# Self attention's output product in three passes of split operands, GpSimd's second norm ahead of its scatters, and the last rounds in another order

## The edit

The output product takes its operands in a high and a low part, in three passes. ScalarE makes the high part of the weight and GpSimd the low one, once; ScalarE's copy of `o` is now the high part, and VectorE subtracts it for the low one, between the two halves of the softmax preparation. GpSimd does the second norm of tile `r` before, not after, the scatters of tile `r - 2`. In the last round that has a new tile, the turn of `o`, the output product and the residual are moved ahead, and the matmuls that only keep TensorE busy are placed anew.

```diff
 # GpSimd, the rounds
+                if r == 0:
+                    pool.wait_ge(w_hi_ok, 4)
+                    pool.wait_ge(bf_full, 1)
+                    pool.tensor_tensor(wf_lo[:, :, :], w_f[:, :, :], fp(wf_hi[:, :, :]), ALU.subtract).then_inc(w_ok, 1)
...
                 if 0 <= r - 2 < G:
                     slots(r - 2)
-                    scatter(r - 2)
                 if 0 <= r < G:
                     rstd_2(r)
+                if 0 <= r - 2 < G:
+                    scatter(r - 2)
 # ScalarE
+            act.wait_ge(wf_in, 16)
+            nc.scalar.activation(wf_hi[:, :, :], w_f[:, :, :], ACT.Copy).then_inc(w_hi_ok, 1)
             for r in range(-2, G + 2):
...
                     copy_v(r + 1)
+                if r == G - 1:
+                    copy_ot(r)
                 if 0 <= r - 1 < G:
                     copy_xt2(r - 1)
                 if 1 <= r + 2 < G:
                     norm_1(r + 2)
-                if 0 <= r < G:
+                if 0 <= r < G - 1:
                     copy_ot(r)
 # VectorE; bias_max is parted into add_distance and top
+            def o_low(i):
+                dve.wait_ge(ot_ok, i + 1)
+                if i:
+                    dve.wait_ge(f_full, i)
+                else:
+                    dve.wait_ge(x_out, G * 16)
+                dve.tensor_tensor(o_lo[:, :, :].rearrange("p u t -> p (u t)"), ot_b[:, :],
+                                  fp(o_t[:, :, :]).rearrange("p u t -> p (u t)"), ALU.subtract).then_inc(ot_lo_ok, 1)
...
                 if 0 <= r + 1 < G:
-                    bias_max(r + 1, 0)
-                    bias_max(r + 1, 1)
+                    add_distance(r + 1, 0)
+                    top(r + 1, 0)
+                if 0 <= r < G:
+                    o_low(r)
+                if 0 <= r + 1 < G:
+                    add_distance(r + 1, 1)
+                if 1 <= r + 2 < G:
+                    xt_low(r + 2)
+                if 0 <= r + 1 < G:
+                    top(r + 1, 1)
...
-                if 1 <= r + 2 < G:
-                    xt_low(r + 2)
+                if r == G - 1:
+                    residual(r)
                 if 0 <= r - 1 < G:
                     choose(r - 1)
-                if 0 <= r < G:
+                if 0 <= r < G - 1:
                     residual(r)
 # TensorE
@@ turn_prob
-                        pe.wait_ge(ot_ok, i)
+                        pe.wait_ge(ot_lo_ok, i)
@@ out_project
                 for t in range(KC):
-                    for u in range(KC):
-                        mm = pe.matmul(f_b[:, t * D:(t + 1) * D], o_t[:, u, t * P:(t + 1) * P], w_f[:, u, :], start=(u == 0), stop=(u == KC - 1))
+                    for n, (a, b) in enumerate(PASSES):
+                        if a:
+                            pe.wait_ge(ot_lo_ok, i + 1)
+                        for u in range(KC):
+                            mm = pe.matmul(f_b[:, t * D:(t + 1) * D], (o_t, o_lo)[a][:, u, t * P:(t + 1) * P], (wf_hi, wf_lo)[b][:, u, :],
+                                           start=(n == u == 0), stop=(n == len(PASSES) - 1 and u == KC - 1))
@@ the rounds
+                if r == G:
+                    keep_busy(pe, q_b, ident, 2)
                 if r == G + 1:
                     keep_busy(pe, q_b, ident, 1)
                 if 0 <= r - 2 < G:
                     count(r - 2)
-                if r == G:
-                    keep_busy(pe, q_b, ident, 4)
...
                     mix(r, 1)
+                if r == G - 1:
+                    keep_busy(pe, q_b, ident, 2)
+                    turn_o(r)
                 if 0 <= r - 1 < G:
                     turn_2(r - 1)
+                if r == G - 1:
+                    out_project(r)
                 if 0 <= r + 1 < G:
                     scores(r + 1)
-                if 0 <= r < G:
+                if 0 <= r < G - 1:
                     turn_o(r)
...
-                if 0 <= r < G:
+                if 0 <= r < G - 1:
                     out_project(r)
```

More of the change, by code:

```diff
@@ L879, with self_attention @@
 SKIP = float(4 * EXPERTS * CAP)
-def self_attention(nc, ins, scratch, w_expert, we_in, ident, out, w_raw, w_hi, w_lo, w_f, xt_lo, upto_r, ones, q_t, bv_wide, xt_lo_ok, w_hi_ok, w_ok, x1, xn, xt, w_r, bq, bk, bv, mask, bf, alibi, upto, rank, token,
+def self_attention(nc, ins, scratch, w_expert, we_in, ident, out, w_raw, w_hi, w_lo, w_f, wf_hi, wf_lo, o_lo, xt_lo, upto_r, ones, q_t, bv_wide, xt_lo_ok, w_hi_ok, w_ok, x1, xn, xt, w_r, bq, bk, bv, mask, bf, alibi, upto, rank, token,
                    stats, mv, rstd, shift, bk_mask, xg, x_out, q_scaled, bk_ok, wkv_in, wq_in, wf_in, small_in, late_in, x_in, aggr_ok, var_ok, rstd_ok, shift_ok, xn_ok, xt_full, xt_ok):
@@ L908, in self_attention @@
         o_sb = sb("o_sb", [P, KC, D])
-        o_t = sb("o_t", [P, KC, GT])
+        o_t = sb("o_t", [P, KC, GT], F32R)
         x2 = sb("x2_tile", [P, KC, D])
@@ L958, in self_attention @@
             sem(n) for n in ("xt2_full", "xt2_ok", "l_full", "logit_ok", "lexp_ok", "picked", "onehot_ok"))
-        n_full, place_ok, taken_ok, own_place, late, slot_ok, gate_set = (
-            sem(n) for n in ("n_full", "place_ok", "taken_ok", "own_place", "late", "slot_ok", "gate_set"))
+        n_full, place_ok, ot_lo_ok, own_place, late, slot_ok, gate_set = (
+            sem(n) for n in ("n_full", "place_ok", "ot_lo_ok", "own_place", "late", "slot_ok", "gate_set"))
         sent = [sem(f"sent{s}") for s in range(RB)]
@@ L1246, in spread_k, with add_distance @@
                                          in1=mask[:, :].unsqueeze(2).broadcast_to(wide), op0=ALU.add, op1=ALU.mult).then_inc(k_ok[0], 1)
-            def bias_max(i, j):
+            def add_distance(i, j):
                 wide = [P, KC, HS // 2 * SQ]
@@ L1254, in bias_max, with top @@
                                   alibi[:, j * GT:(j + 1) * GT].unsqueeze(1).broadcast_to(wide), ALU.add).then_inc(biased, 1)
+            def top(i, j):
                 dve.wait_ge(biased, i * 2 + j + 1)
                 dve.tensor_reduce(rmax[:, j, :, 0], prob[:, j], AX.X, ALU.max).then_inc(max_ok, 1)
+            def o_low(i):
[6 more added lines that the diff above has]
+                                  fp(o_t[:, :, :]).rearrange("p u t -> p (u t)"), ALU.subtract).then_inc(ot_lo_ok, 1)
             def xt_low(i):
@@ L1319, in give_slots @@
                                   taken[:, :, :].broadcast_to(wide), ALU.add).then_inc(place_ok, 1)
-                dve.wait_ge(place_ok, i + 1)
-                dve.tensor_tensor(taken[:, 0, :], n_b[:, KC * EXPERTS:(KC + 1) * EXPERTS], taken[:, 0, :], ALU.add).then_inc(taken_ok, 1)
-                dve.wait_ge(taken_ok, i + 1)
+                dve.wait_ge(place_ok, i * 2 + 1)
+                dve.tensor_tensor(taken[:, 0, :], n_b[:, KC * EXPERTS:(KC + 1) * EXPERTS], taken[:, 0, :], ALU.add).then_inc(place_ok, 1)
+                dve.wait_ge(place_ok, i * 2 + 2)
                 dve.tensor_tensor(place[:, :, :], place[:, :, :], fp(onehot[:, s]), ALU.mult).then_inc(own_place, 1)
@@ L1417, in scores @@
                 if i >= 3:
-                    pe.wait_ge(place_ok, i - 2)
-                    pe.wait_ge(taken_ok, i - 2)
+                    pe.wait_ge(place_ok, (i - 2) * 2)
                 for c in range(KC):
@@ L1462, in out_project @@
                 pe.wait_ge(ot_ok, i + 1)
+                if i == 0:
+                    pe.wait_ge(w_ok, 4)
                 for t in range(KC):
-                    for u in range(KC):
-                        mm = pe.matmul(f_b[:, t * D:(t + 1) * D], o_t[:, u, t * P:(t + 1) * P], w_f[:, u, :], start=(u == 0), stop=(u == KC - 1))
+                    for n, (a, b) in enumerate(PASSES):
[4 more added lines that the diff above has]
+                                           start=(n == u == 0), stop=(n == len(PASSES) - 1 and u == KC - 1))
                 mm.then_inc(f_full, 1)
@@ L1766, in first_of_self @@
     place = dict(craw=alias("craw", [P, CS, KC, D]))
-    own = dict(w_raw=alias("w_self_raw", [P, 3, KC, D]), w_lo=sb("w_self_lo", [P, 3, KC, D], F32R), w_f=sb("w_f", [P, KC, D]))
+    own = dict(w_raw=alias("w_self_raw", [P, 3, KC, D]), w_lo=sb("w_self_lo", [P, 3, KC, D], F32R),
+               w_f=alias("w_f", [P, KC, D]), wf_lo=sb("w_f_lo", [P, KC, D], F32R))
     place.update(wq_raw=alias("w_q_raw", [P, 2, KC * H * DK]), wq=alias("w_q", [P, 2, KC * H * DK], F32R))
@@ L1777, in first_of_self @@
     own["xt"] = sb("xt", [P, 2, KC, GT], F32R)
+    own["o_lo"] = alias("o_lo", [P, KC, GT], F32R)
     own["xg"] = sb("xg", [P, KC, D])
@@ L1837, in perceiver @@
         ident = ctx.enter_context(nc.sbuf_tensor("identity", [P, P], F32))
+        with nc.sbuf_tensor("w_f_hi", [P, KC, D], F32R) as wf_hi:
+            pass
         empty = ctx.enter_context(nc.sbuf_tensor("empty_rows", [EP, RW], F32))
         own, place = first_of_self(nc, ctx)
+        own["wf_hi"] = wf_hi
         with ExitStack() as first:
```

## The program it belongs to

```python
x = x + xattn(layernorm(x), ctx, ctx, W_Q, W_K, W_V, W_O)   # cross attention, 16 heads
x = x + attn(layernorm(x), Wq, bq, Wk, bk, Wv, bv, Wf, bf)  # self attention
x = x + ffn(layernorm(x), w_router, w_gate, w_up, w_down)   # 32 experts, each token to one

def attn(x, ...):                  # 16 heads of 16 features
    scores = einsum('bhqd,bhkd->bhqk', q, k) / 4 + alibi
    out = einsum('bhqk,bhkd->bhqd', softmax(scores), v)
    return out.reshape(B, S, D) @ Wf + bf

def ffn(x, ...):                   # capacity C = 160 tokens for an expert
    top1 = argmax(softmax(xt @ w_router))
    slot = top1 * C + (how many earlier tokens chose the same expert), dropped from C on
    buf = zeros(E * C, H).at[slot].set(xt)
    ...
```

## Where the time went without the edit

| | before |
|---|---|
| time, median of 3 runs | 1696.65 us (1694.21 to 1699.59) |
| profiled execution: its own time, its span | 1696.37 us, 1694.6 us |
| TensorE busy (matmuls) | 1643.0 us, 97% |
| VectorE, ScalarE, GpSimd busy | 1110.2, 1001.5, 906.5 us |
| stretch 1420 to 1500 us (self attention, 80 us): TensorE, VectorE, ScalarE, GpSimd busy | 74.6, 62.6, 59.3, 62.3 us |
| granted TensorE clock 1380 to 1500, 1500 to 1540, 1540 to 1560, 1560 to 1580 us | 1.00, 0.89, 0.87, 0.74 |

### Profiler output for the unedited kernel

How to read it: one execution, slowest core, us unless ns; L and a number is a source line. 1 busy time by engine, 2 the same in 40 slices (tenths; PEclk the granted TensorE clock), 3 DMA queues, 4 the chain that set the end, 5 groups by cost and what they waited for, 6 DMA issues and landing times. The chain is left out here.

```text
span 1694.6 us, 43188 instructions
## 1 busy us (share of the span) xinstructions
PE 1643.0 (97%) x13976; PEld 1431.9 (85%) x13976; DVE 1110.2 (66%) x2446; ACT 1001.5 (59%) x2547; POOL 906.5 (53%) x1072
## 2 busy tenths in 40 slices
PE   7999999999999999999999999999999999997998
PEld 5888888888888898988888888888887788884987
DVE  6677767676766777667667677767676587772222
ACT  5656566666666666666566656566665577771221
POOL 4828273645546373728282827373644577774233
PEclk9999999999999999999999999999999999997999
DMA  4414141323323241414150514241422366763592
GB/s 179 132 41 118 53 115 65 99 71 87 90 68 100 58 107 51 121 37 128 37 137 24 135 49 109 60 114 59 112 79 56 115 191 202 217 193 124 194 338 73
DMA packets 128538, 183.82 MB, mean 108 GB/s; under 512 B 29961, under 2 KB 77837, under 8 KB 128081
## 3 DMA queue, kind: packets, MB, share of 16 engines
q1 hardware_dynamic: 123376, 170.06, 35.1%
q0 software_dynamic: 4480, 12.14, 1.9%
q10 hardware_dynamic: 608, 0.66, 0.1%
HBM read 147.31 MB, written 37.04 MB: 109 GB/s over the span
## 5 line engine op out<-in xcount | busy, mean ns | idle before, releaser
L387 POOL TENSOR_TENSOR prob<-prob,rinv 128x512 f32<-128x512 f32 x224 | 229.4, 1045 | 456.0 <-DVE rinv L601 455.9
L712 PE MATMUL s_bank<-ct,qu 128*128 128x258 f32 x3072 | 424.5, 287 | 3.9 <-ACT prob L486 1.9
L712 PEld LDWEIGHTS s_bank<-ct,qu 128*128 128x128 f32 x3072 | 391.4, 189 | 25.1 <-ACT prob L486 11.4
L712 PE MATMUL u_bank<-pt,cs 128*128 128x512 f32 x1536 | 378.6, 395 | 0.3 <-ACT pt L454 0.3
L486 ACT ACTIVATE prob<-s_bank,negmax 128x257 f32<-128x257 f32 x512 | 241.4, 474 | 223.5 <-DVE negmax L597 213.6
L712 PEld LDWEIGHTS u_bank<-pt,cs 128*128 128x128 f32 x1536 | 279.7, 188 | 58.6 <-ACT pt L454 0.5
L597 DVE TENSOR_REDUCE negmax<-s_bank 128x1 f32<-128x257 f32 x512 | 205.3, 418 | 80.0 <-PE s_bank L712 80.0
L593 DVE TENSOR_SCALAR u<-u_bank,c_last_group 128x512 f32<-128x512 f32 x128 | 96.2, 751 | 181.7 <-ACT u L475 181.7
L475 ACT ACTIVATE u<-u_bank,c_last_group 128x512 f32<-128x512 f32 x128 | 88.1, 688 | 149.6 <-PE u_bank L712 149.6
L370 POOL TENSOR_TENSOR craw<-craw,clast 128x512 f32<-128x512 f32 x128 | 172.0, 1349 | 8.0 <-DMA clast<-in_ctx 8.0
L380 POOL TENSOR_TENSOR cs<-craw,cs 128x512 fp32r<-128x512 f32 x128 | 170.5, 1332 | 10.3
(11 more groups left out here) (196 smaller groups left out, 2575.2 us busy)
## 6 DMA issues: line engine op xcount, KB each, us to landing
ct_raw<-in_ctx_t SPq DMA_DIRECT2D x128, 258.0 KB, 2.7
craw<-in_ctx SPq DMA_DIRECT2D x128, 256.0 KB, 3.5
w_expert<-in_w_ffn SPq DMA_DIRECT2D x32, 768.0 KB, 6.6
clast<-in_ctx SPq DMA_DIRECT2D x128, 128.0 KB, 3.7
buf_d<-empty_rows SPq DMA_DIRECT2D x16, 642.5 KB, 6.2
rows<-buf_d SPq DMA_DIRECT2D x32, 257.0 KB, 3.5
v_d<-v_sb SPq DMA_DIRECT2D x16, 272.0 KB, 4.2
v_bd<-v_d SPq DMA_DIRECT2D x64, 68.0 KB, 2.3
```

The source lines that it names most:

```text
L387: pool.tensor_tensor(half, half, rinv[:, b % 2, :].unsqueeze(2).broadcast_to([P, RT, P]), ALU.mult).then_inc(p_scaled, 1)
L712: mm = pe.matmul(out, w, m, start=first and i == 0, stop=last and i == len(terms) - 1)
```

## Timing with the edit

Run time stayed within half a per cent, up by 0.39%.

The changed kernel takes 1703.46 us (median of nine runs, 1700.14 to 1711.0), beside 1696.01 us before (nine runs, 1694.02 to 1699.59). The ratio is 1.0039, with a 95% interval of 1.0027 to 1.0052: slower by 0.4%, or 7.4 us.

What follows compares the result with a forecast made beforehand. The prediction took a ring of engines, 13.2 to 13.7 us against 12.89, to bound the rounds. Its sum was about zero, 4.5 us for rounds + 1 for splitting the weight - 5.5 in the last rounds: 1696.0 us, range 1685.0 to 1705.0.

Steps and rivals of the forecast that it cites:

- 5.5 us won in the last rounds: Emptying rounds: turning o first, an earlier residual and fewer filler matmuls bring the last scatter about 5.5 us forward.
- The ring of first norm, copy of `o`, low part, maxima, choosing, residual, second norm and scatters: Self attention rounds: with the first norm behind the scatters, a closed chain across engines sums to 13.2 to 13.7 us, above 12.89.
- I charge 0.35 us each: Steady self attention rounds: each of some 13 rounds gets 0.35 us longer, 4.5 us in all.
- the lower end: Bottom of the summed length of a self attention round, given as 13.2 to 13.7 us.
- The choosing and the residual: Link of the ring after VectorE's maxima, ahead of the second norm: 3.0 us.
- Second norm and scatters: Last links of the ring: second norm 1.5 us, scatters 2.7 to 3.2 us.
- copying `o` behind the normalising: Link of the ring on ScalarE: normalising and copying o together take 1.8 us.
- the subtraction, additions and maxima: Link of the ring on VectorE: the new subtraction with the additions and maxima behind it takes 2.75 us.
- The prediction's case for slower: GpSimd's whole 0.82 us gap ahead of a scatter stays in the ring: rounds 13.7 us, time 1703 us.
- Saves 0.2 us of TensorE: Output product: twelve short matmuls take about 1.4 us where four long ones took 1.6, saving 0.2 us of TensorE.
- The second norm ahead of the scatters: GpSimd: moved ahead, the second norm no longer waits behind two scatters; busy ScalarE keeps most of that from TensorE.
- TensorE nearly setting it: Self attention before the change: TensorE nearly sets the 12.89 us round; its largest wait, about 1.05 us, is for the second norm.

## Review

### Why the prediction was wrong

The forecast was no change: 1696.0 us, from 4.5 us lost in the rounds, 1 us for splitting the weight and 5.5 us won in the last rounds. Measured were 1703.46 us, 7.4 us more than before and near the upper end of the stated range (1705 us).

The main cause of the outcome: the rounds of the self attention grew from 12.89 to 13.58 us, and the last rounds gave back only some 5 us of it. The split product's work on VectorE and its place there lengthen the round in either order of GpSimd: with the scatters put ahead of the second norm again the rounds took 13.97 us, and with the plain product under the new GpSimd order 12.88 us where nothing disturbed them. Of the 0.69 us, leaving out the new subtraction and the third pass alone gave back 0.31 us, and putting the low part of x back behind the second maximum alone 0.43 us. In the changed kernel that work lies in a ring in which one round's first norm waits for the other round's scatters. In the calmest trace of the change (its last rounds put back, which cost nothing), 13 rounds take 7.6 us more and the span is 5.1 us longer.

- **The ring of first norm, copy of `o`, low part, maxima, choosing, residual, second norm and scatters: right.** The prediction summed it to 13.2 to 13.7 us and it measured 13.59 us, with every link waiting for the one ahead.
- **"I charge 0.35 us each": this is the step that failed.** Of its own sum the prediction took the lower end, 13.24 us, and gave no reason; the middle of its range would have been 0.56 us a round. The commonest round measured 13.58 us, 0.69 us more than before, and 13 rounds cost 7.6 us in the calmest trace (9.0 us at 0.69 us each) and not 4.5.
- **Why the lower end was wrong.** Two terms were too small. The choosing and the residual were priced at 3.0 us from the trace before. They take 3.64 us from the first of their operations to GpSimd's answer (1454.10 to 1457.74 us), and 0.56 us of that is one small VectorE operation that stands while GpSimd subtracts the second maxima: 0.79 us for 0.23 us. The change put the low part of x ahead of the second maximum, so that the choosing follows the maximum at once and meets the subtraction that the maximum releases. With the low part of x put back behind it, the operation took 0.225 us and the round 13.15 us. Second norm and scatters took 4.48 us (1457.74 to 1462.22) for 4.2 at the lower end: the gap ahead of the first scatter, 0.82 us before, was 0.64 us, and the lower sum had 0.3 us. Other terms were too large, which hid part of it: copying `o` behind the normalising took 1.61 us for 1.8, the subtraction, additions and maxima 2.40 us for 2.75.
- **The prediction's case for slower, 13.7 us and 1703 us, is nearly what came, in part by luck.** It rested on the whole gap of 0.82 us staying in the ring; 0.64 us stayed, and the choosing was longer than priced.
- **The Trainium skill's page "SBUF — State Buffer", section "Who interferes with whom", states that a VectorE instruction with two SBUF inputs contends with a GpSimd instruction that reads SBUF, and that the port pair which they share is an exclusive lock.** The traces agree: the operation has two SBUF inputs, and it took 0.22, 0.79 and 1.99 us as it met the end of a subtraction, the most of one, and two in a row.
- **"Saves 0.2 us of TensorE": not seen.** From the output product's first matmul to the next piece TensorE took 1.54 us before (1445.68 to 1447.22 us) and 1.77 us after (1451.72 to 1453.49), as the product waits there for the low part of `o`. It had little effect, since TensorE's wait for the second norm fell from 12.6 to 0.5 us over some 12 rounds and the ring of the other engines set the round instead.
- **The second norm ahead of the scatters: freed what was said, and was needed.** With the scatters ahead again and the split product kept, rounds took 13.97 us and the kernel 1713.47 us. The round before was already a ring, through the second maximum, the scatters and the second norm, which the prediction read as TensorE nearly setting it.
- **The last rounds: 5.5 us forecast, 5.1 us measured, for the wrong reason.** With turn, residual and filler matmuls put back in the old order they took 37.2 us, as with the new order (37.4 us). There the second norm ahead of the scatters had already taken away the wait of 3.96 us, and the output product behind it took 1.66 us for 3.76 us. With the new order kept and the scatters ahead again they took 39.4 us, for 42.5 us before. So either part brings most of the gain, and the prediction gave it to the order alone.
- **The missing term.** In the trace of the change itself three stops of TensorE, told below, lengthened three rounds by 7.6 us; the prediction had no such term, nor one for the 2.0 us behind the last scatter that stand in the calmest trace and that no run explains. How much of the 7.4 us between the medians comes from such stops is not shown, since one execution of each kernel was traced; the lowest runs lie 6.1 us apart (1700.14 and 1694.02 us).

The longer round does not account for every kernel's time. With the plain product, GpSimd's order and the new last rounds the commonest round was 12.88 us, yet that kernel took 1703.14 us, with runs from 1696.47 to 1708.13 us: GpSimd's order did not pay without the product either. In its trace TensorE waited 12.1 us for the DMA of the values (1.0 us before) and stopped twice; why is open. With the low part of x put back the round was 0.43 us shorter and the kernel no faster (1705.77 us).

### What to carry to other kernels

In a pipeline of engines that take their work in order, a move on one engine is priced by following every ring from an operation back to itself one round later: the round is as long as the longest ring, and putting one piece ahead of another closes a ring for the piece that falls behind. When such a sum comes out as a range, the gaps and meetings inside it must be priced in the new order, and not from the old trace. A small operation on VectorE that reads two SBUF inputs can be as long as the GpSimd instruction that it meets (here 0.79 us for 0.23 us, beside a subtraction of 1.05 us), so what stands between the two deserves a place on purpose. And a shorter round is not yet a faster kernel: look for the next wait, here the DMA of the values and the stops told below.

### What the runs showed of the hardware

TensorE stops now and then for 0.5 to 4.1 us with nothing to wait for that the profile shows. In the timeline of after, the router's matmuls are cut in two by such a stop:

```profile
1505.75 0.28 PE L1514 MATMUL bank<-w_r,xt 128*128 128x32 f32 x1
...
1510.17 0.86 PE L1514 MATMUL bank<-w_r,xt 128*128 128x32 f32 x4 [4.14 <-issue]
```

The windows of the same stretch show busy times by engine, the granted clock, the share of DMA and its GB/s:

```profile
1504.00:1506.00 2.00, 2.00 (x72) 1.80 (x73) 1.23 (x3) 0.60 (x1) 1.82 (x6) 1.00 0.95 299
1506.00:1508.00 2.00, 0.02 (x1) 0.02 (x1) 0.86 (x2) 1.57 (x3) 2.00 (x4) 1.00 0.97 358
1508.00:1510.00 2.00, 0.00 (x0) 0.00 (x0) 0.95 (x2) 0.00 (x0) 1.52 (x2) 0.71 0.64 240
1510.00:1512.00 2.00, 1.83 (x10) 1.83 (x10) 0.00 (x0) 0.03 (x1) 0.00 (x0) 0.50 0.10 30
1512.00:1514.00 2.00, 2.00 (x11) 2.00 (x11) 1.40 (x3) 1.08 (x2) 0.04 (x1) 0.50 0.32 62
1514.00:1516.00 2.00, 2.00 (x13) 2.00 (x12) 1.86 (x6) 0.95 (x5) 1.67 (x5) 0.59 0.80 193
```

TensorE is idle from 1506.0 to 1510.2 us while the DMA engines are up to 97% busy, and the clock is 0.50, the lower of its two levels (1.2 GHz), until between 1514 and 1516 us. That round took 17.33 us. The clock fell to 0.50 in the same way at the other two stops in the trace of after and at the two with the low part of x behind the second maximum; right after the stops of the other kernels below it stayed at 1.00.

The packets of the instruction queue stand in the trace's records, 16 KB each. In the trace of after 26 of them lie between 1340 and 1556 us, one to some 250 of the 6495 TensorE instructions there. Below is every such stop of over 0.5 us in that stretch of the eight traces, with the packet that ended last before TensorE went on; both are counted from the start of the span. "Scatters ahead again" and "last rounds as before" are the change with that part undone, "low part of x behind" is the change with that subtraction behind the second maximum again, and "plain product" is the kernel before with GpSimd's new order and the new last rounds alone. The change with GpSimd's first norm ahead of the scatters too, and the change without the third pass, have no such stop.

```
kernel                 TensorE stops (us)      instruction packet (us)   from its end to TensorE's return
before                 1442.62 to 1443.56      1441.15 to 1442.05        1.51
after                  1421.13 to 1423.96      1421.66 to 1422.62        1.34
after                  1463.86 to 1466.65      1464.11 to 1465.21        1.44
after                  1506.03 to 1510.17      1507.80 to 1508.76        1.41
scatters ahead again   1340.63 to 1341.17      1338.64 to 1339.69        1.48
plain product          1483.39 to 1484.91      1482.58 to 1483.56        1.35
plain product          1524.46 to 1526.49      1524.31 to 1525.24        1.25
low part of x behind   1458.45 to 1460.81      1458.61 to 1459.55        1.26
low part of x behind   1500.81 to 1503.47      1501.14 to 1502.27        1.20
last rounds as before  1460.92 to 1461.45      1459.23 to 1460.19        1.26
```

All ten times TensorE went on 1.20 to 1.51 us after a packet had ended. The other packets, of 25 or 26 in each trace, came without such a stop. So in these stops TensorE very likely waits for its next instructions. That their packet was held up by the loads of the expert weights is a guess: no run took those loads away, and the DMA engines were as busy without a stop (1.05 from 1506 to 1508 us in the trace of before). The Trainium skill's page "Runtime: NRT & Kernel Launch", section "Instruction fetch mechanics", states that an engine's instructions are refilled in 16 KiB blocks by a DMA queue of its own and that the cost is mostly hidden. The packet size agrees; if the stops are that cost, it is up to 4.1 us here, with a stretch at half clock behind five of the ten. With one trace of each kernel it is open whether the new order is hit more often: three stops stand in the trace of after and one in that of before, but none in two of the other kernels with the new order.

With the scatters ahead again the clock fell without such a stop: TensorE waited 2.12 us for the second norm up to 1450.16 us, the granted clock was 0.84 from 1450 to 1452 us and 0.50 from 1452 to 1458 us. Four of the 13 rounds took 15.65 to 16.02 us for 13.97 us.
